# Three of sixteen products of states and C moved from VectorE to GpSimd in a selective scan

## What was changed

Units 2, 9 and 14 of each sequence's 16 have their product with C made by GpSimd. ScalarE copies the C rows of such a unit from PSUM to one of two new SBUF buffers, ahead of the decay of the unit after next. GpSimd makes the product of unit k-3 behind the input of unit k. Products of VectorE and of GpSimd are counted by two semaphores, and the copies of C by a third; who waited for the product of a unit waits for the right count, and the scan that reuses a slot of the states also waits for GpSimd's product. VectorE leaves these units out.

```diff
+            Cs = [isb(f"Cs{i}", [P, NS * SEQ]) for i in range(2)]
...
+            ON_POOL = (2, 9, 14)
...
                     def repeat_c(k):
-                        need(pe, hc_done, k - 1)
+                        if k >= 2 and on_pool(k - 2):
+                            pe.wait_ge(c_kept, by_pool(k - 2))
+                        elif k >= 2:
+                            pe.wait_ge(hc_done, by_vector(k - 2))
                         repeat(ps_C[k % 2], 2, k).then_inc(c_made, 1)
...
-                        pe.wait_ge(hc_done, k + 1)
+                        if on_pool(k):
+                            pe.wait_ge(hp_done, by_pool(k))
+                        else:
+                            pe.wait_ge(hc_done, by_vector(k))
...
+                    def keep_c(k):
+                        act.wait_ge(c_made, k + 1)
+                        need(act, hp_done, by_pool(k) - 2)
+                        nc.scalar.copy(Cs[by_pool(k) % 2][:, :], ps_C[k % 2][:, :]).then_inc(c_kept, 1)
...
                     for k in range(UNITS):
                         if k + 2 < UNITS:
                             keep_b(k + 2)
+                        if k and on_pool(k - 1):
+                            keep_c(k - 1)
                         if k + 1 < UNITS:
                             decay(k + 1)
...
                     def scan(k):
                         dve.wait_ge(dA_ready, k + 1)
                         dve.wait_ge(dBu_done, k + 1)
+                        if k >= 4 and on_pool(k - 4):
+                            dve.wait_ge(hp_done, by_pool(k - 4))
...
-                        if 1 <= k <= UNITS:
+                        if 1 <= k <= UNITS and not on_pool(k - 1):
                             weight(k - 1)
...
+                    def weight(k):
+                        pool.wait_ge(c_kept, by_pool(k))
+                        pool.wait_ge(scan_done, k + 1)
+                        nc.gpsimd.tensor_tensor(hc[k % RING][:, :, :].rearrange("p j l -> p (j l)"), Cs[by_pool(k) % 2][:, :],
+                                                hs[k % 4][:, :, :].rearrange("p j l -> p (j l)"), ALU.mult).then_inc(hp_done, 1)
...
-                    for k in range(UNITS):
-                        inputs(k)
+                    for k in range(UNITS + 3):
+                        if k < UNITS:
+                            inputs(k)
+                        if k >= 3 and on_pool(k - 3):
+                            weight(k - 3)
+                        if k >= UNITS:
+                            continue
```

More of the change, by code:

```diff
@@ L433, in selective_scan @@
             b_made, b_kept, c_made, du_ready, dBu_done = (sem(s) for s in ("b_made", "b_kept", "c_made", "du_ready", "dBu_done"))
-            dA_ready, scan_done, hc_done, summed = sem("dA_ready"), sem("scan_done"), sem("hc_done"), sem("summed")
+            dA_ready, scan_done, summed = sem("dA_ready"), sem("scan_done"), sem("summed")
+            hc_done, hp_done, c_kept = sem("hc_done"), sem("hp_done"), sem("c_kept")
             gated, out_made, x_added = sem("gated"), sem("out_made"), sem("x_added")
@@ L439, in selective_scan, with on_pool, by_pool, by_vector @@
             SP_AT = ((1, 3), (2, 4))
+            ON_POOL = (2, 9, 14)
+            def on_pool(k):
+                return k % PER in ON_POOL
+            def by_pool(k):
+                return sum(on_pool(i) for i in range(k + 1))
+            def by_vector(k):
+                return k + 1 - by_pool(k)
             def piece(hf):
```

## The computation

```python
def step(h, inp):
    d, b, c, uu = inp
    dA = jnp.exp(d[..., None] * A[:, None, :, :])
    h = dA * h + (d * uu)[..., None] * b[:, :, None, :]
    y = jnp.sum(h * c[:, :, None, :], axis=-1)
    return (h, y)
_, ys = jax.lax.scan(step, h0, (d_t, b_t, c_t, u_t))
y = jnp.moveaxis(ys, 0, 2) + uc * D[:, None, None, :]
y = y * jax.nn.silu(z)
```

## The kernel as it stood

| | us |
|---|---|
| median of three runs | 4617.66 |
| lowest, highest | 4611.27, 4621.48 |
| profiled execution: its time, its span | 4610.12, 4607.5 |
| busy: TensorE, VectorE, ScalarE, GpSimd (whole span) | 4151.5, 3684.9, 3309.1, 2551.7 |
| VectorE's 256 scans, busy | 310.4 |
| VectorE's 256 products with C, busy | 170.0 |
| GpSimd's inputs of the scan, busy | 324.9 |

### One profiled run, no edit

How to read it: one execution, slowest core, us unless ns; L and a number is a source line. 1 busy time by engine, 2 the same in 40 slices (tenths; PEclk the granted TensorE clock), 3 DMA queues, 4 the chain that set the end, 5 groups by cost and what they waited for, 6 DMA issues and landing times. The chain is left out here.

```text
span 4607.5 us, 147709 instructions
## 1 busy us (share of the span) xinstructions
PE 4151.5 (90%) x58824; PEld 3055.8 (66%) x58824; DVE 3684.9 (80%) x7093; ACT 3309.1 (72%) x6161; POOL 2551.7 (55%) x3050
## 2 busy tenths in 40 slices
PE   6888849499589999999999999999999999899996
PEld 4666636377447776777767777677767777677775
DVE  4999945466478888888878888788878888788884
ACT  5777713266367877888878888788878888788885
POOL 1777710311066665666656666566656666566662
PEclk8999969799799999999999999999999999999998
DMA  1000000233121111111112111121111211111111
GB/s 28 15 15 15 11 10 0 51 59 60 49 47 44 42 34 49 49 34 42 34 47 51 34 42 35 46 52 34 42 47 34 51 34 41 48 34 41 35 37 55
DMA packets 188686, 176.08 MB, mean 38 GB/s; under 512 B 130927, under 2 KB 171128, under 8 KB 177144
## 3 DMA queue, kind: packets, MB, share of 16 engines
q1 hardware_dynamic: 184952, 166.45, 15.1%
q10 hardware_dynamic: 3072, 0.40, 0.1%
HBM read 23.82 MB, written 4.20 MB: 6 GB/s over the span
## 5 line engine op out<-in xcount | busy, mean ns | idle before, releaser
L2228 POOL TENSOR_TENSOR l_qk<-l_qk,l_t 128x512 f32<-128x512 f32 x768 | 972.6, 1272 | 565.9 <-DVE l_t L2045 565.6
L1687 PE MATMUL l_ps_w<-l_Wqkv,l_sT 128*128 128x512 f32 x2304 | 1159.2, 612 | 25.9 <-DMA l_Wqkv<-in_w_qkv_dram 12.0
L2257 POOL TENSOR_TENSOR l_qk<-l_qk,l_rn 128x512 f32<-128x512 f32 x768 | 798.1, 1050 | 21.5
L1873 ACT ACTIVATE l_sq<-l_ps_w 128x512 f32<-128x512 f32 x768 | 460.3, 599 | 226.3 <-PE l_ps_w L1687 220.8
L1687 PEld LDWEIGHTS l_ps_w<-l_Wqkv,l_sT 128*128 128x128 f32 x2304 | 395.5, 192 | 255.9 <-issue 190.0
L2030 DVE TENSOR_REDUCE l_n<-l_sq 128x8 f32<-128x512 f32 x768 | 509.5, 674 | 67.4 <-ACT l_sq L1873 51.3
L1697 PE MATMUL l_ps_t<-ident,l_qk 128*128 128x128 f32 x3072 | 472.3, 276 | 10.3 <-POOL l_qk L2257 4.1
L1697 PEld LDWEIGHTS l_ps_t<-ident,l_qk 128*128 128x128 f32 x3072 | 355.4, 141 | 99.4 <-issue 76.0
L1749 PE MATMUL l_ps_o<-l_PTz,l_Vs 128*64 128x64 f32 x6144 | 404.9, 230 | 8.9 <-issue 7.5
L1749 PEld LDWEIGHTS l_ps_o<-l_PTz,l_Vs 128*64 128x64 f32 x6144 | 314.9, 138 | 124.6 <-ACT l_PTz L1914 78.4
L1749 PE MATMUL l_ps_o<-l_PTz,l_V 128*64 128x64 f32 x6144 | 386.9, 223 | 10.9 <-issue 10.7
(11 more groups left out here) (284 smaller groups left out, 9508.3 us busy)
## 6 DMA issues: line engine op xcount, KB each, us to landing
l_Vs<-l_V SPq DMA_DIRECT2D x96, 768.0 KB, 5.4
l_Vs<-l_V SPq DMA_DIRECT2D x96, 128.0 KB, 5.3
l_Wqkv<-in_w_qkv_dram SPq DMA_DIRECT2D x12, 768.0 KB, 4.7
m_stack<-m_T SPq DMA_DIRECT2D x192, 32.0 KB, 1.9
a_qs<-a_qs SPq DMA_DIRECT2D x96, 64.0 KB
a_ks<-a_ks SPq DMA_DIRECT2D x32, 192.0 KB
l_xs<-X SPq DMA_DIRECT2D x96, 64.0 KB
l_xf<-X SPq DMA_DIRECT2D x96, 64.0 KB
```

The costliest lines, as they stand in the source:

```text
L1687: nc.tensor.matmul(ps_w[j % 2][:, :], sT[:, t * P:t * P + P], Wqkv[:, c * CH:c * CH + CH], start=True, stop=True).then_inc(qkv_made, 1)
L1873: nc.scalar.activation(sq[c % 2][:, :], ps_w[j % 2][:, :], ACT.Square).then_inc(sq_done, 1)
L2228: nc.gpsimd.tensor_tensor(qk[:, 4 * t + c, :], qk[:, 4 * t + c, :], t2[c % 2][:, :], ALU.add).then_inc(roped, 1)
L2257: nc.gpsimd.tensor_tensor(v, v, rn[:, t, HC * c:HC * c + HC].unsqueeze(2).to_broadcast([P, HC, D]), ALU.mult).then_inc(scaled, 1)
```

## On the chip

Change in run time: +1.2%.

| | before | changed |
|---|---|---|
| median us (lowest to highest) | 4619.57 (4611.27 to 4627.06), 4 runs | 4676.98 (4674.10 to 4679.77), 4 runs |
| ratio, 95% interval | | 1.0125 [1.0105, 1.0144] |
| profiled execution: span us | 4607.5 | 4671.2 |

The kernel became 57.4 us slower. The windows view of the changed kernel, in the stretch of the earlier trace rows: length, then busy us (instructions) of PE, PEld, DVE, ACT, POOL, then TensorE's granted clock, the DMA share and GB/s.

A forecast was written before the change was run, and what follows sets the result against it. VectorE bounds the kernel before; moving 48 products offers 28 us, but a loop through the other engines was expected to cost 24 to 43 us instead, likeliest 33. Predicted 4650 us, 8 times in 10 between 4608 and 4672.

The forecast's parts named there:

- VectorE bounds the stage: Where the change acts, VectorE was taken to set the pace, busy 128.31 of 130 us.
- 48 products are 28 us of it: On VectorE, taking away 48 of 256 products at 0.58 us each offers 28 us, expected not to be collected.
- a loop through GpSimd, TensorE and ScalarE takes the pace over: In the scan stage, each moved product delays sums, B rows, decay and scan, costing about 0.77 us instead of saving 0.58.
- VectorE's small operations: On VectorE, between scans: they hide part of the 0.77 us loop cost in some units.
- The size of the loop: Over the 48 moved products: 0.5 to 0.9 us lost on each, 24 to 43 us, likeliest 33.
- the step that failed: On TensorE behind the wait: start of sums to next copy of B takes 1.28 us, as before the change.
- ScalarE's copies lie in the same loop: On ScalarE, the extra copies delay the next decay, inside the same loop; no separate size given.
- The other side: Engines run far enough ahead that the loop never binds; 28 us come back, 4590 us; faster by over 0.2%: 0.12.

## Afterwards

### Why the prediction was right in direction and wrong in size

The main cause of the outcome, 4676.98 us against 4619.57, is a product that GpSimd delivers too late for TensorE, which takes its work in program order. On GpSimd the product of a unit stood behind the scan's input of the third unit after it. TensorE's sums waited for it, the B rows behind the sums were late, ScalarE's next copy and decay with them, and VectorE's scan waited for the decay. Moving the product up by one input, with nothing else changed, took the kernel from 4673.3 to 4623.1 us. In numbers, the scan stage became 61.0 us longer, some 41 by this loop and 20 by a fall of TensorE's clock that the wait brought with it.

- **That VectorE bounds the stage, and that 48 products are 28 us of it.** Right for the kernel before. The work left VectorE (products 170.0 us busy before, 138.5 after), but VectorE was busy only 109 of 130 us afterwards: the saving became idle time.
- **That a loop through GpSimd, TensorE and ScalarE takes the pace over.** Right in every link: the sums started 0.05 us behind GpSimd's product, the copy of B 1.39 us after that, the decay 0.48 and the scan 0.91 later, each within 0.11 us of what the prediction took (0.1, 1.28, 0.48, 0.88). In the unit where this was read the loop cost 0.47 us and not 0.77, because a gate, one of VectorE's small operations, stood ahead of the scan from which it is counted; the prediction had allowed for that.
- **The size of the loop, put a little low.** I had 0.77 us for each moved product and took 0.5 to 0.9, 24 to 43 us in all and likeliest 33. With TensorE's clock held the scan stage ended 41.0 us later than before, at the upper end of that; by the medians of whole executions, which spread over some 11 us, it is 48. The two plain units cost 0.62 us each (with them alone on GpSimd a sequence took 30.66 us in place of 29.42), within what I allowed. Unit 2, with GpSimd's step input ahead of the product and an output projection behind the sums, cost about 1.52 us. I had named both, but took them as roughly offset by VectorE's small operations.
- **The term that was missing, and the step that failed.** The prediction took all of TensorE's durations at the clock of the kernel before, and so put a slower TensorE behind the new wait at nothing, without a reason. The wait of 2.13 us in unit 2 was followed in 10 of 14 sequences by a granted clock of about half: in one of them 0.51 for the 6.8 us after it, with sums of 2.02 us instead of 1.13 and a projection of 1.81 instead of 1.00, both inside the loop. It came to 19.7 us over 14 sequences. With four products of the identity and a tile of zeros put into that wait the clock held at 1.00 and the kernel took 4656.3 us, though TensorE did more, against 4673.3 for the changed kernel timed for that comparison. The loop alone, 41 to 48 us, would have left the time inside the stated range of 4608 to 4672 us; the clock's 17 to 20 us took it out.
- **That ScalarE's copies lie in the same loop.** They do lie there, but cost little: added alone to the kernel before they took it from 4607.7 to 4612.0 us, hardly clear of noise.
- **The other side, that the engines run ahead and 28 us come back.** It did not come. Even with the product made one input earlier the kernel took 4623.1 us against 4608.1: the waits for the product and for the decays shrank (63.7 to 23.9 and 60.8 to 20.1 us), and the scans began to wait for GpSimd's inputs, 12.7 us.

### What to carry to other kernels

Work moved to an engine with idle time still has to arrive when the next engine's program order asks for it; follow the moved result through the in-order queues until it comes back to the engine that was relieved, and compare that path with the time that engine takes for the same units. If the path is longer, the place of the moved work in its new engine's order matters more than its length: here one place was worth 50 us, 17 of them through the clock, and the move itself had promised 28. And where the new wait is on TensorE, price its matmuls after the wait at the lower clock as well.

### What the runs showed of the hardware

TensorE's clock fell after a short wait in an otherwise dense stage: idle from 384.46 to 386.60 us, then 0.51 until 393.40. It fell so in 10 of 14 sequences, and in the other four an equal wait was followed by no fall. The Trainium skill's page "TensorE: Matmul & The Clock Gate", section "What's actually happening", says that the clock has a half and a full state, chosen by how busy TensorE has lately been; the trace agrees, with 0.51 and 1.00 and with the clock held where the wait was filled. What decides between the equal waits was not tried.

VectorE and GpSimd can hold each other up. In the kernel before with ScalarE's copies of C added and VectorE reading them, VectorE's f32 product of 128x512 took 1301 ns on average with both operands in SBUF, against 657 ns with one in PSUM. The operand itself did not cost this: 47 of these 48 products started while GpSimd was at an input of the scan, and took 0.95, 1.28 or 1.76 us or close to it, each ending 0.53 to 0.56 us after that input; the last one, with GpSimd idle, took 0.66 us. GpSimd waited in its turn: its step input of 128x256 took 1.17 to 1.19 us in the 15 places where it started beside such a product, and 0.72 to 0.74 elsewhere in the steady part. "SBUF — State Buffer" of the Trainium skill, section "SBUF: two separate sides", says that a VectorE operation with two SBUF inputs and a GpSimd operation that reads SBUF lock each other out of a shared pair of ports, whichever starts first keeping them to its end; the trace agrees, with 1.28 us beside GpSimd and 0.66 without it.
